# Expert numbers of the tiles on GpSimd, and scatters with their index ready ahead of gathers

## The edit

GpSimd makes the expert number of each tile, by pairwise additions on one partition, as soon as the running sum of tile counts is there (`cum_ready`), and VectorE no longer does. A scatter's index column is copied ahead of it, in the tile before, and in the loop body the scatter stands ahead of the gather. One clock-keeping matmul is dropped from the last group.

```diff
@@ -244,7 +244,7 @@
         names = """
-            alone at_ready ... conv_ready cross_ready dA_ready dab_lo dab_hi
+            alone at_ready ... conv_ready cross_ready cum_ready dA_ready dab_lo dab_hi

...
@@ -523,6 +523,18 @@
 
             done = FIRST + LASTB * PER + 1
             chain = Count(gp, s["pool"], done, wait_alone)
+
+            gp.wait_ge(s["cum_ready"], 1)
+            cum = ne8[0:1, 2, :]
+            chain.mark(gp.tensor_scalar(more_i[:], cum[:, NE - 1:NE], -float(MIN_TILES), None, ALU.add))
+            chain.link(gp.tensor_tensor(big[0:1], lane[0:1, 0:MTA].unsqueeze(2).to_broadcast([1, MTA, NE]),
+                                        cum.unsqueeze(1).to_broadcast([1, MTA, NE]), ALU.subtract))
+            chain.link(gp.tensor_scalar(big[0:1], big[0:1], 0.0, None, ALU.is_ge))
+            for n in (4, 2):
+                chain.link(gp.tensor_tensor(big[0:1, :, 0:n], big[0:1, :, 0:n], big[0:1, :, n:2 * n], ALU.add))
+            chain.link(gp.tensor_tensor(tile_e[0:1], big[0:1, :, 0], big[0:1, :, 1], ALU.add))
+            gp.tensor_scalar(tile_ei[:], tile_e[0:1, :], float(NE - 1), None, ALU.min).then_inc(s["tile_ready"], 1)
+
             gp.wait_ge(s["hit_ready"], 1)
             by_m = [P, 2 * TILES, MTA]
             gp.tensor_tensor(vtab[:, :, 0:MTA], hit,
@@ -547,12 +559,10 @@
                 chain.settle_alone()
                 fetch(par, idx_in[par][:, :])
 
-            def scatter(chain, t, idx, rows_, first):
+            def scatter(t, idx, rows_, first):
                 if not first:
                     gp.wait_ge(s["scattered"], 16 * t)
-                copy_idx(chain, idx, t)
                 wait_alone(gp, s["eo_ready"], t + 1)
-                chain.settle_alone()
                 gp.indirect_dma_start(out, bass.IndirectOffsetOnAxis(ap=idx[:, :].bitcast(U32), axis=0), rows_, None,
                                       compute_op=ALU.add).then_inc(s["scattered"], 16)
 
@@ -569,18 +579,24 @@
             gather(chain, 4, 0, 2)
             gather(chain, 5, 1, 2)
 
+            copy_idx(chain, idx_out[0], 0)
+            copy_idx(chain, idx_out[1], 1)
+            chain.settle_alone()
             gp.wait_ge(s["base_stored"], 16 * (BATCH + 1))
-            scatter(chain, 0, idx_out[0], eo[0], True)
-            scatter(chain, 1, idx_out[1], eo[1], False)
-            done -= 1
+            scatter(0, idx_out[0], eo[0], True)
+            scatter(1, idx_out[1], eo[1], False)
+            copy_idx(chain, idx_out[0], 2)
+            chain.settle_alone()
+            done += chain.n - 3 * 3
 
             def body(t, par, m):
-                chain = Count(gp, s["pool"], done + 2 * t + 1, wait_alone)
+                chain = Count(gp, s["pool"], done + 3 * t, wait_alone)
+                scatter(t - 1, idx_out[1 - par], eo[1 - par], False)
+                copy_idx(chain, idx_out[par], t)
+                copy_idx(chain, idx_last, t)
                 gather(chain, t + 3, 1 - par, m + 2)
-                scatter(chain, t - 1, idx_out[1 - par], eo[1 - par], False)
             used = tiles_from_3(gp, body)
-            chain = Count(gp, s["pool"], done + 2 * used + 1, wait_alone)
-            scatter(chain, used - 1, idx_last, eo_last, False)
+            scatter(used - 1, idx_last, eo_last, False)
 
             wait_alone(gp, gathered[0], 16 * ((used + 4) // 2))
             wait_alone(gp, gathered[1], 16 * ((used + 3) // 2))
@@ -1040,7 +1056,7 @@
                                 stop=(n == 2 * TILES - 1))
             ins.then_inc(s["tab_ps"], 1)
             meanwhile(3)
-            keep_clock(7)
+            keep_clock(6)
 
             def slot_weights():
                 pe.wait_ge(s["wtab_ready"], 3)
@@ -1402,7 +1418,9 @@
             ve.wait_ge(s["rank_ps"], 1)
             chain.link(ve.tensor_scalar(ne8[:, 0, :], tA[:, N:N + NE], 1.0 / P, (P / 2 - 0.5) / P, ALU.mult, ALU.add))
             chain.link(ve.tensor_scalar(ne8[:, 1, :], ne8[:, 0, :], ROUND, -ROUND, ALU.add, ALU.add))
-            chain.link(ve.tensor_tensor_scan(ne8[:, 2, :], ones[:, 0:NE], ne8[:, 1, :], 0.0, ALU.mult, ALU.add))
+            ve.tensor_tensor_scan(ne8[:, 2, :], ones[:, 0:NE], ne8[:, 1, :], 0.0, ALU.mult, ALU.add)\
+                .then_inc(s["cum_ready"], 1)
+            ve.wait_ge(s["cum_ready"], 1)
             chain.link(ve.tensor_tensor(ne8[:, 3, :], ne8[:, 2, :], ne8[:, 1, :], ALU.subtract))
 
             chain.link(ve.scalar_tensor_tensor(place, ne8[:, 3, :].unsqueeze(1).to_broadcast(by_e), float(P),
@@ -1431,11 +1449,6 @@
                                  pos[:, 3, n].unsqueeze(2).to_broadcast([P, TILES, P]), ALU.is_equal)\
                     .then_inc(s["at_ready"], 1)
 
-            chain.mark(ve.tensor_scalar(more_i[:], ne8[0:1, 2, NE - 1:NE], -float(MIN_TILES), None, ALU.add))
-            chain.link(ve.tensor_tensor(big, lane[:, 0:MTA].unsqueeze(2).to_broadcast([P, MTA, NE]),
-                                        ne8[:, 2, :].unsqueeze(1).to_broadcast([P, MTA, NE]), ALU.is_ge))
-            chain.link(ve.tensor_reduce(tile_e[:], big, AX.X, ALU.add))
-            ve.tensor_scalar(tile_ei[:], tile_e[0:1, :], float(NE - 1), None, ALU.min).then_inc(s["tile_ready"], 1)
             ve.wait_ge(s["tab_ps"], 1)
             chain.link(ve.tensor_scalar(slot_row[:], tB[:, 0:MTA], padrow[:, 0:1], None, ALU.add))
             ve.tensor_tensor(slot[:], slot_row[:], tB[:, MTA:2 * MTA], ALU.add).then_inc(s["slot_ready"], 1)
```

More of the change, by code:

```diff
@@ L246, in build @@
         names = """
-            alone at_ready base_ready base_stored bc_ready c_expA c_eye c_pool conv_ready cross_ready dA_ready dab_lo dab_hi
+            alone at_ready base_ready base_stored bc_ready c_expA c_eye c_pool conv_ready cross_ready cum_ready dA_ready dab_lo dab_hi
             darow_ready dat_ps dat_ready q_ready qrow_ready qb_in den_ready dn_ps dtA_ready dtgate_ready dtx_ready dve e_ready eo_ps eo_ready
```

## What the kernel has to compute

```python
xn = layernorm(x)                              # 4 x 256 tokens of 256
# attn branch: a Mamba2 block and then a mixture of experts, top 2 of 8
h = mamba2(rmsnorm(xn, norm_mamba_w), ...) + xn
xf = rmsnorm(h, norm_moe_w)
logits = xf @ gate_w.T
vals, idx = lax.top_k(logits, 2)
wts = softmax(vals)
combine = sum(one_hot(idx, 8) * wts[..., None], axis=1)
hid = silu(einsum('td,efd->tef', xf, w1))      # w1: 8 x 1024 x 256
eo = einsum('tef,edf->ted', hid, w2)
h = h + einsum('ted,te->td', eo, combine)
# ffn branch: relu(xn @ up)^2 @ down, plus (xn @ expert_weight) * (sum of the top 2 gate logits), layernorm
return x + h + ffn(xn, ...)
```

## Where the time went without the edit

| | before |
|---|---|
| median of 3 runs | 335.09 us (334.78 to 335.91) |
| the profiled execution's own time | 334.71 us |
| its span | 332.8 us |
| TensorE matmul busy | 300.7 us (90%) |
| TensorE matmul busy from 240 to 260 us, in the expert phase | 20.00 of 20.00 us |
| VectorE busy | 223.7 us (67%) |
| ScalarE busy | 171.4 us (52%) |
| GpSimd busy | 140.5 us (42%) |
| mean granted clock of TensorE | 0.976 of full |
| chain that ended last, largest share | DMA `out<-xf,idx_out` 23% |

### Profiler output for the unedited kernel

One profiled execution on the slowest core, in us unless ns is written; L12 is line 12 of the kernel. 1 busy time (PEld: TensorE's weight loads), 2 busy tenths in 40 slices (PEclk: granted clock), 3 DMA queues, 4 the chain that ended last, 5 costly groups with the idle time before them and its releaser, 6 DMA issues.

```text
span 332.8 us, 6826 instructions
## 1 busy us (share of the span) xinstructions
PE 300.7 (90%) x2054; PEld 269.6 (81%) x2054; DVE 223.7 (67%) x478; ACT 171.4 (52%) x280; POOL 140.5 (42%) x192
## 2 busy tenths in 40 slices
PE   7996989999899989989886999999999999999940
PEld 5885768876787868866665899999999999999940
DVE  3277779576785767598695786776767676767620
ACT  1855347644448428452201475666755765567500
POOL 5440075212552046312115324656556656565641
PEclk9998999999999999999999799999999999999995
DMA  6943999420024100600005396577566765676131
GB/s 231 365 167 132 355 350 306 169 84 1 0 80 142 33 0 0 198 26 32 2 33 170 132 294 182 163 227 225 176 162 223 229 175 162 225 224 177 32 48 16
DMA packets 26192, 49.46 MB, mean 149 GB/s; under 512 B 1968, under 2 KB 17888, under 8 KB 26176
## 3 DMA queue, kind: packets, MB, share of 16 engines
q1 hardware_dynamic: 22192, 43.63, 39.0%
q0 software_dynamic: 3984, 5.64, 8.7%
HBM read 44.22 MB, written 5.04 MB: 148 GB/s over the span
## 4 chain that ended last, share of the span: by engine, by line
DMA 24%; issue 8%; PE 7%; DVE 7%; POOL 7%; POOLq 1%; DVEq 0%
DMA out<-xf,idx_out 23%; POOL idx_out L535 4%; PE bank L1077 4%; DMA xn<-xf_s,slot 2%; DVE spare L1256 1%; PE bank L910 1%; POOL out L556 1%; POOL xn L538 1%; DVE spare L1266 1%; POOL idx_in L535 1%; DVE x L1430 1%; DVE spare L1271 1%; DVE xf L1250 0%; PE bank L785 0%; DVE topi L1194 0%
## 5 line engine op out<-in xcount | busy, mean ns | idle before, releaser
L1077 PE MATMUL bank<-h,spare 128*128 128x128 f32 x640 | 76.3, 278 | 0.5 <-DVE h L1448 0.5
L1077 PEld LDWEIGHTS bank<-h,spare 128*128 128x128 f32 x640 | 74.6, 195 | 0.8 <-DVE h L1448 0.8
L785 PE MATMUL bank<-xhT,dense 128*128 128x256 f32 x272 | 61.1, 380 | 0.0
L1454 DVE TENSOR_TENSOR w_parts<-w2s,w_parts 128x1024 fp32r<-128x1024 f32 x40 | 47.3, 1221 | 15.3 <-ACT w_parts L738 15.3
L785 PEld LDWEIGHTS bank<-xhT,dense 128*128 128x128 f32 x272 | 50.9, 190 | 7.2 <-ACT spare L632 0.2
L1093 PE MATMUL bank<-w_parts,hs_hi 128*128 128x256 f32 (+1 forms) x160 | 46.9, 293 | 1.2 <-DVE xf L1515 1.2
L1095 PE MATMUL bank<-w_parts,hs_lo 128*128 128x256 f32 (+1 forms) x160 | 45.2, 282 | 0.0
L1094 PE MATMUL bank<-w_parts,hs_hi 128*128 128x256 f32 (+1 forms) x160 | 45.1, 282 | 0.0
L738 ACT CAST w_parts<-w2s 128x1024 fp32r x40 | 39.8, 1043 | 6.7 <-issue 6.7
L753 ACT CAST hs_hi<-xhT 128x512 fp32r<-128x512 f32 x40 | 24.8, 620 | 34.8 <-PE bank L1095 34.7
L1460 DVE TENSOR_TENSOR hs_lo<-xhT,hs_hi 128x512 fp32r<-128x512 f32 x40 | 27.7, 692 | 18.2 <-ACT hs_hi L753 18.0
(11 more groups left out here) (196 smaller groups left out, 463.8 us busy)
## 6 DMA issues: line engine op xcount, KB each, us to landing
spare<-in_w1T SPq DMA_DIRECT2D x19, 1024.0 KB, 5.0
w2s<-in_w2T SPq DMA_DIRECT2D x8, 1024.0 KB, 11.8
dense<-da_s SPq DMA_DIRECT2D x8, 512.0 KB, 4.5
spare<-q_s SPq DMA_DIRECT2D x4, 512.0 KB, 4.1
dense<-in_in_projT SPq DMA_DIRECT2D x1, 1160.0 KB, 6.6
dense<-in_up SPq DMA_DIRECT2D x1, 1024.0 KB, 8.8
dense<-in_down SPq DMA_DIRECT2D x1, 1024.0 KB, 11.5
out<-sh SPq DMA_DIRECT2D x4, 256.0 KB, 4.4
```

Of the source, the lines that this page charges most:

```text
L785: ins = pe.matmul(out_, l, r, start=(n == 0), stop=(n == len(pairs) - 1))
L1077: ins = pe.matmul(pH[par][n][:, j * P:(j + 1) * P], w1[par][:, k, f * P:(f + 1) * P], xT[:, par, k, :], start=(k == 0), stop=(k == KD - 1))
L1454: ve.tensor_tensor(w2_half(1 - par, 1, n), w2s[:, bass.ds(e, 1), at, :].rearrange("p e k d -> p (e k d)"), w2_half(1 - par, 0, n).bitcast( ...
```

## Measured

Change in run time: +1.5%.

The change makes the kernel slower: 340.28 us against 335.42 us in the same session, ratio 1.0146, 95% interval 1.0115 to 1.0177, so 3.9 to 5.9 us. The profiled span grows from 332.8 to 338.9 us.

The account below looks back on a forecast made before the run. The prediction took TensorE to be full in the steady phase, so that only the hand-over into the expert phase and the end decide. Gains of 0.35 + 0.6 + 2.8 = 3.75 us gave 331.3 us, range 329.5 to 332.8.

Parts of the forecast that it names:

- TensorE is full in the expert phase, and nothing waits for scatters: Steady expert phase: TensorE busy 20.00 of 20.00 us, late scatters hold up nothing, so removed copies gain nothing until the end.
- A gather has some 2 us of slack behind the scatter: Expert loop: behind three copies and a scatter each gather lands about 4 us later in its tile, with some 2 us slack.
- Without the copy, scatters catch up: Late scatters, by the end: with scatters first and index columns ready, the one before the last goes at 318.1 us.
- The way to the other side: Expert loop: GpSimd's copies stretch, TensorE waits 0.3 us in each of 16 tiles, about 336.1 us; chance of slower 0.03.
- Slots 0.35 us earlier: Hand-over into the expert phase: VectorE, rid of the expert numbers, waits only for the slot table; slots about 0.35 us earlier.
- The first gather 0.6 us faster: Hand-over: w1 loads start some 4 us earlier, so the first gather meets less traffic and lands an estimated 0.6 us faster.
- The end, 2.8 us: Kernel end: with scatters first and index columns ready, the last scatter starts at 322.1 to 322.5 us, 2.8 us less.

## Afterwards

### Why the prediction was wrong

I forecast 331.3 us, 3.75 us less; the kernel took 340.28 us against 335.42 us, 4.9 us more. The main cause: with the scatter ahead of the gather in one GpSimd program, every gather waits until the scatter before has landed, and that landing ends behind the load of an expert's weights w1 beside it, which in turn hangs on TensorE; it grew to about 6 us, so gathered rows reach TensorE just too late. Tiles take 6.99 us instead of 6.66, 5.7 us over 17 tiles. Three runs show it, each against 334.72 us for the kernel before. The loop change alone took 338.17 us, with its gain at the end included; with the gather put back ahead of the scatter it took 332.69 us; with the changed order kept and half of each w1 load left out, 333.85 us. The rest of the loss is the expert numbers on GpSimd: that part alone took 336.66 us, 1.9 us more.

- **TensorE is full in the expert phase, and nothing waits for scatters.** Right for the kernel before. It says what is bound, not how far off the next bound is.
- **A gather has some 2 us of slack behind the scatter.** This is the step that failed. I let the gather land about 4 us later in its tile and kept 2 us. Before, from the eighth tile on, a tile's rows landed 5.6 to 6.0 us ahead of TensorE's transpose of them; after, from the seventh to the twentieth, 0.04 to 0.2 us ahead. The move took all of the slack and more. I had counted from the time the rows of a scatter are ready, as if GpSimd were on time. It never was: before, each scatter left 2.6 us or more after its rows were weighed; that of the tenth tile went at 262.50 us, though its rows were ready at 257.6. A gather ahead of it doesn't mind. In the new order it inherits the lateness.
- **Without the copy, scatters catch up.** They didn't, as a scatter's landing is no constant: from the fourth scatter on, where a w1 load ran beside it, it came 0.4 to 0.7 us after that load's, whenever the scatter had been issued. Before, a scatter at 242.27 us landed at 246.88, with a load issued at 241.31 and 4.9 us long; after, one at 244.16 landed at 250.50, with a load issued at 244.95. A scatter sent with its load or up to 1.1 us ahead of it, rather than 1 us behind, only takes longer: the median rose from 4.6 to 6.1 us. With 0.8 us between a landing and the next issue that is 6.9 us, more than a tile. With half of each w1 load left out GpSimd did catch up: its scatters then left 3.1 us ahead of the next load and landed in 3.8 us. The Trainium skill, "DMA: Bandwidth & Descriptors", section "Queues, rings and completion order", says that each DMA engine takes turns between its queues packet by packet. The traces agree with it: in the kernels before and after, from the fourth scatter on, one beside a load took 4.4 to 6.8 us and one without 3.7 to 3.9 us.
- **The way to the other side.** I named it, a later gather and 0.3 us of waiting in each of 16 tiles, with copies as the cause and 336.1 us as the price. The size, 0.33 us a tile, came true; the cause was the wait for the landing, not the copies: with three copies a tile and the gather first, tiles were 6.66 us apart. A chance of 0.03 for it was far too low for a slack that no row had measured.
- **Slots 0.35 us earlier.** Wrong in sign: they came 8.19 us after the rank sums instead of 7.75. I priced what VectorE was rid of (1.02 us) and not what GpSimd would take (4.80 us), nor that GpSimd's own product for the slot table and the first gather stand behind it. The numbers alone on GpSimd cost 0.57% (0.30 to 0.84), about 1.9 us; with the table product first it was no better, 337.21 us.
- **The first gather 0.6 us faster.** Also wrong in sign: it landed in 6.20 us instead of 5.37. I let the w1 loads beside it start some 4 us earlier and be out of its way. Counted from the rank sums they started 2.1 us earlier, 2.87 us ahead of the gather rather than 0.34, and still ran beside it. With the numbers alone on GpSimd the landing was 5.95 us, with the loads held until the slots were ready 5.64 us; but with the table product first, where the loads went out 0.40 us after the gather, it was 6.12 us. Why it grew stays open.
- **The end, 2.8 us.** The mechanism was right, the size was 2.1 us. I had the scatter before the last leave 0.5 us after its rows, and the last 0.2 to 0.6 us after the landing of that one. They left 0.8 us after the rows and 0.9 us after the landing. A gather for a tile that nobody needs also stood ahead of the last scatter, but it isn't the reason: with the gather put back ahead and none between the last two scatters, the last one left 1.09 us after its rows, against 1.11. In that kernel this gain is about the whole of the 2.0 us. (The scatter at 320.19 us that I gave to tile 17 is that of tile 18, counted from 0; the sum doesn't change.)

Of the work moved to GpSimd, the span of one small operation depends on its neighbour: the same 26 elements of `tile_ei` took 1.13 us beside VectorE's lane tables and 0.30 us behind them. The Trainium skill, "SBUF — State Buffer", section "SBUF: two separate sides", calls the port pair that both share an exclusive lock, held for a whole instruction, also by a VectorE operation with two inputs in SBUF against a GpSimd operation that reads SBUF. The lane tables have two such inputs, and these numbers agree with it. One scatter issued beside VectorE's split of w2 took 2.51 us on GpSimd (1.59 us is common before), another beside the next split 1.72 us; no run here took VectorE's work away, so what lengthens them isn't shown.

The clock-keeping matmul that was dropped was not tried alone. The two halves without it cost 0.57% and 1.06%, the whole 1.46%, which agrees within their intervals.

### What to carry to other kernels

In an engine that issues both, put what feeds the bottleneck ahead of what only leaves, when the latter waits for a landing; then make the copies early for the end's sake, which gave 2.1 us here. Before counting slack for a moved transfer, measure how late its engine runs already, and price its landing at the place where it will go, beside whichever loads run there. Price a moved chain by what the receiving engine takes for it and by what stands behind it there.

### What the runs showed of the hardware

- A scatter of 128 rows of 1 KB with addition took a median of 3.8 us to land with half w1 loads (109 GB/s in all), mostly issued 3.1 us behind it, 4.6 us where it mostly went about 1 us after a full load, and 6.1 us where it mostly went together with one or up to 1.1 us ahead of it. The median of the gathers moved only from 2.9 to 3.3 us.
- Seven operations on one partition of at most 208 elements took GpSimd 4.80 us; VectorE made the same numbers with four operations, two of them on 128 partitions, in 1.02 us.
- A TensorE clock granted in full after the first gather bought little, and a lower one cost more. The granted clock was 1.00 from 184 to 192 us (all of it at the upper of the two levels, 2.4 GHz) in the kernel with the w1 loads held back, and the first and the third transpose lay 10.23 us apart, as TensorE then stood idle for 1.02 us before its next product. Before, with a mean of 0.81, part of it at the lower level (1.2 GHz), they lay 10.57 us apart; with the gather put back ahead of the scatter, at 0.66, 12.13 us. TensorE had stood idle for 2.5 us just before the first transpose in these last two and for 0.7 us in the other.
